# Attention scores on two 64-row tiles of the TensorE array, in a fused attention and mixture-of-experts kernel

**Profile.** The page is one execution under the profiler, slowest core; times in us unless marked ns, Lnnn a source line. Parts: engine busy times, 40 slices in busy tenths (PEclk is TensorE's granted clock), DMA queues, the critical chain, the costliest instruction groups (busy, mean ns, idle before and its releaser), DMA issues.

```text
span 1489.1 us, 31901 instructions
## 1 busy us (share of the span) xinstructions
PE 1433.6 (96%) x9308; PEld 1095.8 (74%) x9308; DVE 1140.6 (77%) x3289; ACT 996.2 (67%) x2630; POOL 661.8 (44%) x1107
## 2 busy tenths in 40 slices
PE   4899999999999999999999999999999999979998
PEld 3677777777777777777777777777777777758777
DVE  6877777777777777777777777777777777868886
ACT  3677767777777777776777777777777676663333
POOL 3444444444445544444444444554444444432222
PEclk8999999999999999999999999999999999998999
DMA  7444433343344444443334334444444333300000
GB/s 191 105 106 105 101 86 86 86 104 81 84 99 104 104 104 104 104 104 87 86 84 103 84 84 97 104 104 104 104 104 104 89 86 67 69 1 8 15 15 22
DMA packets 61877, 129.37 MB, mean 87 GB/s; under 512 B 11088, under 2 KB 33296, under 8 KB 61840
## 3 DMA queue, kind: packets, MB, share of 16 engines
q1 hardware_dynamic: 57616, 126.82, 36.1%
q10 hardware_dynamic: 4224, 2.10, 0.5%
HBM read 9.87 MB, written 2.10 MB: 8 GB/s over the span
## 4 chain that ended last, share of the span: by engine, by line
PE 85%; DVE 8%; issue 2%; ACT 2%; DMA 1%; SPq 1%; POOL 1%; ACTq 0%; DVEq 0%; POOLq 0%
PE o_ps L997 19%; PE s_ps L958 17%; PE t_ps L971 16%; PE s_ps L960 15%; PE m_ps L1010 4%; PE m_ps L929 4%; DVE neg_max L702 3%; PE m_ps L936 2%; PE m_ps L938 1%; PE m_ps L937 1%; PE t_ps L1128 1%; PE t_ps L1118 1%; DVE probsT L750 1%; ACT probs L517 1%; DVE stats L657 1%
## 5 line engine op out<-in xcount | busy, mean ns | idle before, releaser
L702 DVE TENSOR_REDUCE neg_max<-s_ps 128x1 f32<-128x1024 f32 x512 | 625.4, 1221 | 296.9 <-PE s_ps L960 289.3
L423 POOL TENSOR_TENSOR probs<-probs,rden 128x128 f32<-128x128 f32 x512 | 206.2, 403 | 681.7 <-DVE rden L724 681.7
L532 ACT COPY probsT<-t_ps 128x512 f32<-128x512 f32 (+3 forms) x768 | 345.8, 487 | 196.4 <-PE t_ps L971 194.1
L958 PE MATMUL s_ps<-kh_stack,q_stack 128*128 128x512 f32 x1024 | 441.3, 431 | 12.4 <-ACT probs L519 8.9
L960 PE MATMUL s_ps<-kl_stack,q_stack 128*128 128x512 f32 x1024 | 404.1, 395 | 0.0
L517 ACT ACTIVATE probs<-s_ps,neg_max 128x128 f32<-128x128 f32 (+6 forms) x448 | 312.6, 698 | 121.8 <-DVE neg_max L702 119.3
L971 PE MATMUL t_ps<-ident,probs 128*128 128x128 f32 x2304 | 334.7, 272 | 1.3 <-ACT probsT L532 1.3
L971 PEld LDWEIGHTS t_ps<-ident,probs 128*128 128x128 f32 x2304 | 281.0, 141 | 65.0 <-issue 1.4
L426 POOL TENSOR_SCALAR probs<-probs,rden 128x128 f32<-128x128 f32 (+6 forms) x448 | 311.7, 696 | 0.0
L997 PE MATMUL o_ps<-probsT,v 128*64 128x256 f32 (+1 forms) x2688 | 305.4, 358 | 0.8 <-ACT probsT L532 0.8
L958 PEld LDWEIGHTS s_ps<-kh_stack,q_stack 128*128 128x128 f32 x1024 | 193.3, 189 | 93.8 <-ACT probs L519 30.5
(11 more groups left out here) (129 smaller groups left out, 1381.8 us busy)
## 6 DMA issues: line engine op xcount, KB each, us to landing
kh_stack<-k_high SPq DMA_DIRECT2D x128, 256.0 KB, 4.4
kl_stack<-k_low SPq DMA_DIRECT2D x128, 256.0 KB, 5.6
q_stack<-q_high SPq DMA_DIRECT2D x64, 256.0 KB, 3.5
q_stack<-q_low SPq DMA_DIRECT2D x64, 256.0 KB, 4.9
xcur<-xT SPq DMA_DIRECT2D x31, 512.0 KB, 3.1
wcur<-in_L_attn_Wkv SPq DMA_DIRECT2D x64, 64.0 KB, 3.0
stream<-in_L_attn_x SPq DMA_DIRECT2D x4, 512.0 KB, 5.9
wcur<-in_L_attn_Wq SPq DMA_DIRECT2D x32, 64.0 KB, 3.7
```

The source lines that it names most:

```text
L423: ins = nc.gpsimd.tensor_tensor(pr[:, 0:P], pr[:, 0:P], rden[:, s:s + 1].to_broadcast([P, P]), ALU.mult)
L532: nc.scalar.copy(buf[:, j0:j0 + k, tile_cols(t % 2)], t_ps[g % 2][:, 0:k * P].rearrange("p (j q) -> p j q", q=P))\
L702: nc.vector.tensor_reduce(neg_max[:, s:s + 1], s_ps[s % 2][:], AX.X, ALU.max, negate=True).then_inc(max_ready, 1)
L958: nc.tensor.matmul(s_ps[s % 2][:, half(c)], qs, kh_stack[parity][:, h, half(c)], start=True, stop=False)
```

**Timings so far.**

| | before |
|---|---|
| time, median of 3 runs | 1492.64 us (1492.4 to 1494.19) |
| span of the profiled execution | 1489.1 us |
| PE busy (matmuls) | 1433.6 us, 96% |
| PE weight loads | 1095.8 us, 74% |
| VectorE busy | 1140.6 us, 77% |
| ScalarE busy | 996.2 us, 67% |
| GpSimd busy | 661.8 us, 44% |
| mean DMA rate | 87 GB/s |
| scores' share of the chain that ended last | 17% (first lines, kh) and 15% (kl) |

**Reference program.**

```python
q = (x @ Wq).reshape(B, N, H, Dh).transpose(0, 2, 1, 3)      # Dh = 64, N = 1024
kv = x @ Wkv
k = kv[..., :H * Dh].reshape(B, N, H, Dh).transpose(0, 2, 1, 3)
v = kv[..., H * Dh:].reshape(B, N, H, Dh).transpose(0, 2, 1, 3)
s = jnp.einsum('bhid,bhjd->bhij', q * scale, k)
gm = jax.lax.stop_gradient(jnp.max(s, axis=-1, keepdims=True))   # over all 1024 keys
causal_mask = jnp.triu(jnp.ones((N, N), bool), 1)
p = jnp.where(causal_mask, 0.0, jnp.exp(s - gm))
num = jnp.einsum('bhij,bhjd->bhid', p, v)
out = num / (jnp.sum(p, axis=-1, keepdims=True) + EPS)
```

**Patch.** The scores are formed from three products (qh kh, ql kh, qh kl) in place of four. Each product of 64 rows is run twice, once for each half of the keys: keys 0 to 511 in rows 0 to 63 of the array, into the first PSUM bank, and keys 512 to 1023 in rows 64 to 127, into the second. So a step has six matmuls of 64 rows and 512 columns in three pairs. The queries are copied into both halves of the partitions (`qh_both`, `ql_both`), the keys are split over them (`kh_halves`, `kl_halves`). It takes 16 copies for a pair of heads in place of 12, with the same bytes in all (queries twice as many, keys half).

```diff
-    STACK_DMAS = 12
+    STACK_DMAS = 16
...
-        q_stack = [sb(f"q_stack{i}", [P, 2, N], F32R) for i in range(2)]
-        kh_stack = [sb(f"kh_stack{i}", [P, 2, N], F32R) for i in range(2)]
-        kl_stack = [sb(f"kl_stack{i}", [P, 2, N], F32R) for i in range(2)]
+        qh_both = [sb(f"qh_both{i}", [P, 2, N], F32R) for i in range(2)]
+        ql_both = [sb(f"ql_both{i}", [P, 2, N], F32R) for i in range(2)]
+        kh_halves = [sb(f"kh_halves{i}", [P, 2, HALF], F32R) for i in range(2)]
+        kl_halves = [sb(f"kl_halves{i}", [P, 2, HALF], F32R) for i in range(2)]
...
-            def stack_q(m, parity):
-                for rows, part in ((0, q_high), (DH, q_low)):
-                    for h in range(2):
-                        sp.dma_start(q_stack[parity][rows:rows + DH, h, :].bitcast(F32),
-                                     part[h * DH:(h + 1) * DH, :].bitcast(F32)).then_inc(stacked, 16)
-
-            def stack_k(m, parity):
-                for stack, part in ((kh_stack, k_high), (kl_stack, k_low)):
-                    for rows in (0, DH):
+            def place_q(m, parity):
+
+                for both, part in ((qh_both, q_high), (ql_both, q_low)):
+                    for c in range(2):
                         for h in range(2):
-                            sp.dma_start(stack[parity][rows:rows + DH, h, :].bitcast(F32),
+                            sp.dma_start(both[parity][c * DH:(c + 1) * DH, h, :].bitcast(F32),
                                          part[h * DH:(h + 1) * DH, :].bitcast(F32)).then_inc(stacked, 16)
 
+            def place_k(m, parity):
+
+                for halves, part in ((kh_halves, k_high), (kl_halves, k_low)):
+                    for c in range(2):
+                        for h in range(2):
+                            sp.dma_start(halves[parity][c * DH:(c + 1) * DH, h, :].bitcast(F32),
+                                         part[h * DH:(h + 1) * DH, half(c)].bitcast(F32)).then_inc(stacked, 16)
...
-                qs = q_stack[parity][:, h, tile_cols(t)]
-                for c in range(2):
-                    nc.tensor.matmul(s_ps[s % 2][:, half(c)], qs, kh_stack[parity][:, h, half(c)],
-                                     start=True, stop=False)
-                    last = nc.tensor.matmul(s_ps[s % 2][:, half(c)], qs, kl_stack[parity][:, h, half(c)],
-                                            start=False, stop=True)
+                products = ((qh_both, kh_halves), (ql_both, kh_halves), (qh_both, kl_halves))
+                for i, (queries, keys) in enumerate(products):
+                    for c in range(2):
+                        rows = slice(c * DH, (c + 1) * DH)
+                        last = nc.tensor.matmul(s_ps[s % 2][:, half(c)], queries[parity][rows, h, tile_cols(t)],
+                                                keys[parity][rows, h, :], start=(i == 0), stop=(i == 2))
                 last.then_inc(s_ready, 1)
```

More of the change, by code:

```diff
@@ L333, in place @@
                 return (m & (HP - 1)) * P, ((m >> 3) & (B - 1)) * N
-            def stack_q(m, parity):
-                for rows, part in ((0, q_high), (DH, q_low)):
-                    for h in range(2):
-                        sp.dma_start(q_stack[parity][rows:rows + DH, h, :].bitcast(F32),
-                                     part[h * DH:(h + 1) * DH, :].bitcast(F32)).then_inc(stacked, 16)
-            def stack_k(m, parity):
-                for stack, part in ((kh_stack, k_high), (kl_stack, k_low)):
-                    for rows in (0, DH):
+            def place_q(m, parity):
+                for both, part in ((qh_both, q_high), (ql_both, q_low)):
+                    for c in range(2):
                         for h in range(2):
-                            sp.dma_start(stack[parity][rows:rows + DH, h, :].bitcast(F32),
+                            sp.dma_start(both[parity][c * DH:(c + 1) * DH, h, :].bitcast(F32),
                                          part[h * DH:(h + 1) * DH, :].bitcast(F32)).then_inc(stacked, 16)
+            def place_k(m, parity):
[4 more added lines that the diff above has]
+                                         part[h * DH:(h + 1) * DH, half(c)].bitcast(F32)).then_inc(stacked, 16)
             def prepare_q(m, parity):
                 at_least(sp, low_ready, m * SPLITS + 2)
-                stack_q(m, parity)
+                place_q(m, parity)
             def prepare_k(m, parity):
                 at_least(sp, low_ready, m * SPLITS + SPLITS)
-                stack_k(m, parity)
+                place_k(m, parity)
             sp.wait_ge(xT_ready, 2)
```

**Outcome.** The kernel now needs 8.6% more time.

The changed kernel takes 1622.56 us (median of four runs, 1619.61 to 1623.19) against 1493.41 us for the kernel before in the same comparison: 1.0857 times as long, 95% interval 1.0842 to 1.0872. That is 129 us slower; the forecast was 1462 us, faster.

The account below looks back on a forecast made before the run. The prediction took TensorE to bound the kernel: 0.23 - 0.11 - 0.06 = 0.06 us saved a step, times 512 steps about 30 us, giving 1462 us, with a range from 1385 to 1570 us.

Parts of the forecast that it names:

- the copies move the same bytes off the path: Query and key copies: they move the same bytes off the critical path; no time was counted for them.
- That the pairs overlap: Scores: three pairs of 64-row matmuls run side by side, taking away one interval, 0.23 us a step.
- The price of the array's shape: Borders of the scores: weight loads no longer hidden, 0.11 us behind the scores and 0.06 us at entry, a step.
- a weight load exposed behind the scores: Transposes behind the scores: their weight load, hidden before, comes to light, an estimated 0.11 us a step.
- the entry: Start of the scores, read behind values: second weight load starts 0.11 us behind the first; half counted, 0.06 us.
- The sign of this term: Scores with their borders: net gain 0.06 us a step, about 30 us; faster 0.56, the same 0.06, slower 0.38.
- The prediction's other case: Scores: pairs overlap, but six loads and both shape changes are paid in full, 0.16 us a step more, 1575 us.

**Why the prediction was wrong.**

The changed kernel forms the scores with pairs of 64-row matmuls, which run side by side on two row tiles of the TensorE array, and lays out queries and keys for it with 16 copies for a pair of heads in place of 12. It takes 1622.56 us against 1493.41 us before. The prediction was 1462 us, faster.

**The main cause is the copies, not the matmuls.** The prediction said in one sentence that the copies move the same bytes off the path, and put them at nothing; this is the step that failed. The bytes of a pair are the same, but their place in the queue isn't: eight query copies of 256 KB instead of four are now issued ahead of the load of xcur, the input of the pair after next. xcur lands 13.7 us behind the first query copy instead of 8.6 us; 3.4 of the 5.1 us more are a later issue, 1.7 a slower landing. It had 1.6 us of slack. ScalarE takes it in program order between two steps' exponentials, so it stands for about 3.2 us a pair (98.1 us in all, 0.2 us before), the exponentials behind it come late, the PSUM banks of the scores stay taken, and TensorE idles for about 1.9 us a pair. With the input load (xcur and three weight blocks) issued behind the first query copy and nothing else changed, the changed kernel took 1517.5 us, so 105 of the 129 us are this. With the old matmuls and four more query copies a pair the kernel took 1633.9 us: copies alone bring the wait, the idling and the lower clock, though that kernel also moves more bytes in all (163 MB against 129), so its 140 us don't measure the copies of the change. In the old kernel the same reordering gave 1491.8 us, no change.

The Trainium skill, "DMA: Bandwidth & Descriptors", section on queues, rings and completion order, says that each DMA engine takes the descriptors of a ring in order. The trace is in line with it: issued right behind eight copies xcur was 4.85 us on its way, behind one copy 3.3 us. Whether it is the number of copies or their bytes that delays it wasn't separated. In the changed kernel SyncE needed 2.96 and 3.42 us to issue four copies of 256 KB and 2.39 and 2.52 us for four of 128 KB, so the issues shrink by less than a third with half the bytes.

**The wait costs more than its length.** A pair of heads takes 44.6 us in the changed kernel (from the scores at 779.92 us, also behind such a wait, to those at 824.55) and 41.1 us with the load moved ahead (744.83 - 703.71, between the same query copies). Of these 3.5 us, 1.9 us are TensorE's idle time. The rest is the granted clock: in the 3.9 us behind the wait its mean is 0.57, close to the lower level of 1.2 GHz, and a score block takes 1.57 us instead of 0.89. Where the same wait left the clock at 1.00, as in the pair that begins at 869.06 us, the pair took 43.0 us, so the lower clock costs 1.6 us. 26 pairs of 3.5 us and four of 1.9 us give 99 us, and the first three waits, 3.4 to 5.4 us long, account for most of the rest of the 105 us. The prediction had no term for either.

**That the pairs overlap was right.** The prediction held that two 64-row matmuls on different rows of the array run at the same time, which takes one interval of 0.23 us away. They do: the second pair starts 0.23 to 0.24 us before the third, and the scores' block fell from a mean of 1.00 to 0.90 us.

**The price of the array's shape was too small.** For a step of the attention (one head, 128 queries) the prediction counted 0.23 us saved, 0.11 us for a weight load exposed behind the scores and 0.06 us for the entry, a gain of 0.06 us a step or 30 us. The exposed load was there: from the last score matmul to the transposes it is 0.33 us instead of 0.24. Measured over all neighbours with xcur in time, the score block is 0.10 us shorter, the transposes behind it take 0.055 us more, and what stands ahead of it takes 0.13 to 0.18 us more if it is an fp32 matmul of the full array, 0.10 us more if an fp32r projection, and nothing more if it is the values, which change the array's shape already. The prediction read the entry off a step behind values, the one neighbour that pays nothing more. For that neighbour its sum nearly holds: the block falls from 1.03 to 0.90 us, and with 0.055 us behind it 0.08 us are gained. But only a quarter of the steps have it. Together a pair of heads becomes 0.82 us longer (41.12 against 40.30 us from one first query copy to the next), 0.05 us a step, and in all the difference is 25.7 us: 1517.5 us against 1491.8 us, both with the input load moved ahead. The sign of this term was wrong as well.

The prediction's other case, pairs that overlap but pay their six loads of 0.11 us in full for 0.16 us a step more, doesn't follow from its terms: three pairs of 0.23 us and six loads of 0.11 us are 1.35 us, 0.31 us more than the 1.04 us of that step before. The runs show no such block; it took 0.90 us.

The Trainium skill, "TensorEngine Tiling (Array Packing)", "Key Properties", says that a change of tiling mode, as against a change of tile, drains the TensorE. The trace agrees, with 0.055 us more in the transposes on the way out of the scores and 0.10 to 0.18 us on the way in. That the drain itself is what these intervals hold was not isolated by a run of its own; a weight load that can no longer hide would look the same.

**What to carry to other kernels.**

When a change adds copies to a queue, look at what is issued behind them in the same queue and how much slack it has when its reader comes to it; "same bytes" says nothing about that, and a load for later may go in front for free, as it did here (1491.8 us against 1493.9 in the old kernel). A reader in program order on an engine off the critical path can pass its wait on to the critical engine, which here paid again with its clock. Tiling the array for one stage of a loop whose other stages use it whole cost time at each border here, so it pays only if the stage saves more than these borders take, 0.15 us a step in this kernel.

**What the runs showed of the hardware.**

Idle times of only 1.7 to 2.0 us on TensorE were followed in 24 of 27 cases by 3.9 us at a mean granted clock of 0.56 to 0.69 in the changed kernel. The other three left the clock at 1.00, and so did a wait of 3.4 us. The kernel with full-array matmuls and more copies, with waits of about 2.6 us, shows the same mean clock of 0.96 over 600 us, so it doesn't come from 64-row matmuls. Waits of 0.3 us in the old kernel left the clock at 1.00.

Two 64-row fp32r matmuls of 512 columns on different row tiles, with results in different banks, take the array for 0.23 us together when such a pair stands ahead of them, as long as one of 128 rows.
